# Mixed long and short products on the four quarters of the array, and one load per unit between the two stores

## The chip, the cores and the metric

The kernel runs on one core of one Trainium2 chip. The time is the device time of one execution in microseconds (us). It is given as the median of several runs. A separate execution was profiled, and every duration of an instruction below comes from that one.

## The reference

The input `x` is 32 images of 112 x 112 with 96 channels, float32. The layer is a group normalization followed by a gated depthwise 5 x 5 convolution and two residual additions:

```python
def _gn(v, G=32, eps=1e-5):
    g = v.reshape(B_, H_, W_, G, C_ // G)
    m = jnp.mean(g, axis=(1, 2, 4), keepdims=True)
    s = jnp.var(g, axis=(1, 2, 4), keepdims=True)
    return ((g - m) / jnp.sqrt(s + eps)).reshape(v.shape)

def _L0_conv_ref(x, kernel, alpha, bias):
    conv = lax.conv_general_dilated(x, kernel[:, :, None, :], (1, 1), 'SAME',
        dimension_numbers=('NHWC', 'HWIO', 'NHWC'), feature_group_count=ch)
    gate = conv * alpha[0, 0] + bias[0, 0]
    return gate * x + x

x = x + _L0_conv_ref(_gn(x), kernel, alpha, bias)
```

With g the normalized input, the output is x + g * (alpha * conv(g) + bias + 1). Each normalization group has 3 channels.

## The kernel before

**Units.** The work is cut into 64 units of one normalization group (3 channels) and 16 images. One unit is 12 jobs (4 strips of 28 rows by 3 channels), and a job holds, for each of the 16 images, 28 patches of 2 columns per half. The 128 partitions are two halves of 64. A half holds the 56 positions of a patch (28 rows by 2 columns) and 8 positions of halo. Two jobs make a pair, so a unit has 6 pairs and the program 384.

**Products.** The convolution is done as matrix products with banded weights. The array is used as four quarters of 64 x 64. A quarter is named here by its half of the partitions that it reads (upper = `half` 0, lower = `half` 1) and the half of the output that it writes (`into` 0 or 1). Each pair takes eight products in the upper quarters and eight in the lower ones. `convolve(pair)` (line 365 on) issues the upper products of this pair and the lower products of the pair before in alternation. Of each quarter's four products per pair two are long (16 images x 28 patches = 448 columns) and two are short (16 x 14 = 224 columns, the constants `LOW` and `HIGH`). All operands are float32, and the profile shows each product as two records of a weight load and a matmul.

**Averages.** For the normalization, `average_means` and `average_squares` (helper at line 329) multiply 16-column tiles by a constant matrix. They stand between the `convolve` calls of pairs 2 and 4.

**The other engines.** VectorE (DVE) runs `statistics` (bn_stats, line 230) of the unit three ahead, `first_chain` (lines 241 to 254) of the unit two ahead, and `gate` (line 268), which reads the convolved pair from PSUM and writes `t`. GpSimd (POOL) adds `t` into `x` (line 473) and makes the coefficients (lines 449 to 457). ScalarE (ACT) writes the normalized `g` (line 201) of the next unit, and scales the taps (line 183). All of these follow orders written out by hand; the engines meet at semaphores. `gate` of pair p waits for `pair_convolved`. The products of a pair wait for `pair_gated` of the pair three before, since there are three pairs of PSUM banks. The lower products of a pair wait with `half_convolved` for upper products of the same pair that write the same PSUM region first.

**Transfers.** All transfers are issued by SyncE (SP, lines 129 to 172). `x` has six slots of a unit. A unit is loaded in two chunks of six jobs and stored in two chunks. In the loop, SP issues the store of chunk c of unit u as soon as its three pairs are added (`pair_added`), and behind it the load of chunk c of unit u + 5, into the slot of unit u - 1, after waiting for that chunk's store to have landed (`x_stored`). `statistics` of a unit waits for both its chunks (`x_loaded`).

## Time and profile before

| | us |
|---|---|
| median of 3 runs (lowest, highest) | 955.96 (955.76, 956.75) |
| the profiled execution's own time | 958.07 |
| span of the profiled execution | 956.2 |
| PE busy | 919.5 (96%) |
| PE weight loads (PEld) busy | 738.9 (77%) |
| DVE busy | 889.2 (93%) |
| POOL busy | 869.6 (91%) |
| ACT busy | 662.5 (69%) |
| DMA engines' time in the queue of the loads and stores | 94.7% |

The span is the time from the first to the last instruction, and the 1.9 us to the execution's own time lie around it. The granted TensorE clock is 0.996 of full over the span. Busy time is the union of an engine's instructions. Several engines are over 90%, so the share alone does not tell which one sets the pace; the waits between them do.

### The profile page before, as it was taken

The numbers are of one execution on the slowest core, as the hardware profiler recorded it, in microseconds if no ns is written. First come the engines' busy times: TensorE is split into PE (matmuls) and PEld (weight loads), VectorE is DVE, ScalarE is ACT, GpSimd is POOL, SyncE is SP. The second block draws the span as 40 slices with busy tenths as digits, with TensorE's granted clock in tenths as the row PEclk, the third lists the DMA queues.
The fourth block names the chain that finished last, engine by engine and source line by source line (L and its number), as shares of the span: only waits on it lengthen the run. The fifth ranks groups of instructions, "written<-read, shape, count | busy, mean of one in ns | idle before, by whom it ended". The sixth has DMA issues, their size and how long they took to land.

```text
span 956.2 us, 32520 instructions
## 1 busy us (share of the span) xinstructions
PE 919.5 (96%) x13824; PEld 738.9 (77%) x13824; DVE 889.2 (93%) x1734; ACT 662.5 (69%) x1306; POOL 869.6 (91%) x716
## 2 busy tenths in 40 slices
PE   0799999999999999999999999999999999999996
PEld 0487788788888788778878888888888868878885
DVE  5799999999999999999999999999999999999953
ACT  1667767766866866876766776776786676686670
POOL 0599999999999999999999999999999999999997
PEclk9999999999999999999999999999999999999998
DMA  8869999999999999999999999999999999999745
GB/s 351 366 241 369 399 402 398 397 399 391 405 406 395 398 399 391 407 403 399 398 394 391 403 399 403 401 395 401 392 403 405 395 390 397 392 401 405 290 196 210
DMA packets 42193, 362.74 MB, mean 379 GB/s; under 512 B 5056, under 2 KB 9280, under 8 KB 9280
## 3 DMA queue, kind: packets, MB, share of 16 engines
q1 hardware_dynamic: 42048, 360.67, 94.7%
q8 instruction: 108, 1.77, 0.7%
q14 instruction: 37, 0.30, 0.1%
HBM read 184.49 MB, written 176.16 MB: 377 GB/s over the span
## 4 chain that ended last, share of the span: by engine, by line
PE 89%; DVE 3%; DMA 3%; POOL 2%; issue 1%; SPq 0%; POOLq 0%; ACT 0%; DVEq 0%
PE conv L362 87%; DMA x<-x_in 3%; PE averages L329 3%; DVE moments L230 2%; POOL x L473 2%; DVE t L268 1%; POOLq L58 0%; ACT L194 0%; DVE moments L249 0%; SPq L131 0%; DVE square_sum L254 0%; POOL newton_a L453 0%; DVE scratch L241 0%; SPq L151 0%; POOL rstd L455 0%
## 5 line engine op out<-in xcount | busy, mean ns | idle before, releaser
L362 PE MATMUL conv<-g,weights 64*64 64x448 f32 (+1 forms) x12288 | 915.3, 449 | 0.0
L362 PEld LDWEIGHTS conv<-g,weights 64*64 64x64 f32 x12288 | 701.6, 133 | 173.8 <-issue 82.5
L473 POOL TENSOR_TENSOR x<-x,t 128x896 f32<-128x896 f32 x384 | 796.7, 2106 | 34.3 <-DVE t L268 34.2
L201 ACT ACTIVATE g<-x,shift,rstd 128x336 f32<-128x336 f32 x1016 | 577.0, 662 | 242.9 <-DVE t L268 239.1
L268 DVE SCALAR_TENSOR_TENSOR t<-conv,bias_plus_one,g 128x896 f32<-128x896 f32 x384 | 433.0, 1128 | 42.5 <-PE conv L362 41.7
L230 DVE BATCH_NORM_STATS2 moments<-x 128x6 f32<-128x336 f32 x1024 | 447.5, 495 | 1.3 <-DMA x<-x_in 1.3
L329 PEld LDWEIGHTS averages<-moments,matrices 64*64 64x64 f32 x1024 | 57.8, 136 | 31.0 <-issue 19.6
L329 PE MATMUL averages<-moments,matrices 64*64 64x16 f32 x1024 | 50.1, 204 | 25.7 <-DVE moments L230 25.6
L183 ACT ACTIVATE weights<-taps,tap_scale 128x504 f32<-128x504 f32 x96 | 61.6, 712 | 0.0
L329 PEld LDWEIGHTS averages<-square_sum,matrices 64*64 64x64 f32 x512 | 42.3, 134 | 3.4 <-DVE square_sum L254 3.0
L329 PE MATMUL averages<-square_sum,matrices 64*64 64x16 f32 x512 | 35.8, 193 | 2.3 <-DVE square_sum L254 2.2
L449 POOL TENSOR_TENSOR newton_a<-minus_half_var,rstd_raw 128x16 f32<-128x16 f32 x64 | 14.2, 222 | 25.7 <-DVE rstd_raw L261 25.7
L453 POOL TENSOR_SCALAR newton_a<-newton_b 128x16 f32<-128x16 f32 x64 | 16.2, 253 | 5.6
L455 POOL TENSOR_TENSOR rstd<-newton_a,rstd_raw 128x16 f32<-128x16 f32 x64 | 14.2, 222 | 5.3
L451 POOL TENSOR_TENSOR newton_b<-newton_a,rstd_raw 128x16 f32<-128x16 f32 x64 | 14.2, 222 | 5.0
L457 POOL TENSOR_TENSOR shift<-neg_mean,rstd 128x16 f32<-128x16 f32 x64 | 14.2, 222 | 5.0
L191 ACT ACTIVATE neg_mean<-averages 128x16 f32<-128x16 f32 x64 | 10.1, 158 | 11.8 <-PE averages L329 11.8
L261 DVE RECIPROCAL rstd_raw<-std 128x16 f32<-128x16 f32 x64 | 15.1, 235 | 2.2 <-ACT std L194 2.2
L194 ACT ACTIVATE std<-averages,eps 128x16 f32<-128x16 f32 x64 | 16.8, 262 | 0.0
L192 ACT ACTIVATE minus_half_var<-averages,minus_half_eps 128x16 f32<-128x16 f32 x64 | 16.6, 259 | 0.0
L254 DVE TENSOR_REDUCE square_sum<-moments 128x16 f32<-128x64 f32 x64 | 14.1, 220 | 2.2
L249 DVE SCALAR_TENSOR_TENSOR moments<-scratch,offset 128x32 f32<-128x32 f32 x64 | 13.0, 204 | 2.2
(15 smaller groups left out, 36.9 us busy)
## 6 DMA issues: line engine op xcount, KB each, us to landing
x<-x_in SPq DMA_DIRECT2D x128, 1344.0 KB, 12.1
out<-x SPq DMA_DIRECT2D x128, 1344.0 KB, 8.9
taps<-taps_in SPq DMA_DIRECT2D x32, 252.0 KB, 11.9
matrices<-matrices_in SPq DMA_DIRECT2D x1, 64.0 KB, 8.1
masks<-masks_in SPq DMA_DIRECT2D x1, 1.5 KB, 8.2
alpha<-alpha_in SPq DMA_DIRECT2D x1, 0.5 KB, 8.4
bias<-bias_in SPq DMA_DIRECT2D x1, 0.5 KB, 9.2
```

Of the source, the lines that this page charges most:

```text
L183: last = nc.scalar.activation(blocks[:, :, :, 0:MAIN], taps[:, slot], ACT.Copy, scale=tap_scale[:, variant:variant + 1])
L192: nc.scalar.activation(minus_half_var[:], var_ps, ACT.Identity, scale=-0.5, bias=minus_half_eps[:, 0:1])
L194: nc.scalar.activation(std[:], var_ps, ACT.Sqrt, bias=eps[:, 0:1]).then_inc(std_ready, 1)
L201: last = nc.scalar.activation(g[:, u % G_SLOTS, :, b, 1:1 + PATCHES], x[:, u % X_SLOTS, :, b, :], ACT.Identity, scale=rstd[:, u % 2, b:b + ...
L230: last = nc.vector.bn_stats(moments[:, u % 2, b].rearrange("p e n -> p (e n)"), x[:, slot, :, b, :])
L261: nc.vector.reciprocal(rstd_raw[:], std[:]).then_inc(rstd_raw_ready, 1)
L268: nc.vector.scalar_tensor_tensor(t[:, pair % T_SLOTS], conv[pair % PSUM_PAIRS][:, :, :, 0:PATCHES].rearrange("p n b j -> p (n b) j"), bias ...
L329: return nc.tensor.matmul(columns[into * HALF:(into + 1) * HALF], matrices[inputs, matrix, :], values[inputs], start=start, stop=stop)
L362: return nc.tensor.matmul(conv[pair % PSUM_PAIRS][into * HALF:(into + 1) * HALF, j, :, first:last], weights[inputs, u // UNITS_PER_GROUP % ...
L449: nc.gpsimd.tensor_tensor(newton_a[:], minus_half_var[:], rstd_raw[:], ALU.mult).then_inc(pool_step, 1)
L453: nc.gpsimd.tensor_scalar(newton_a[:], newton_b[:], 1.5, None, ALU.add).then_inc(pool_step, 1)
L473: nc.gpsimd.tensor_tensor(xp, xp, tp, ALU.add).then_inc(pair_added, 1)
```

## The change

Three things change.

- The order of the sixteen products in `convolve`. Before, the four quarters get products of the same length: two rounds of long ones, then two rounds of short ones. Now the order is three stretches. In the first, quarters (upper, 0) and (lower, 0) have one long product while (upper, 1) and (lower, 1) have two short ones. In the second all four have a long one. In the third, (upper, 0) and (lower, 0) have the two short ones, and (upper, 1) and (lower, 1) a long one. The set of products is the same.
- The semaphores that go with it. `half_convolved` (two increments per pair) becomes `upper_done`, four semaphores with one increment each per pair, and each is waited for ahead of the lower product that needs it. `pair_convolved` gets two increments per pair (`LOWER_ENDS = 2`), one at the last product of each lower quarter, and whoever waits for it waits for twice the number.
- The load of a unit of `x` is one transfer with one semaphore. In the loop it is issued between the two stores of unit u, after both chunks' stores of unit u - 1 have landed.

```diff
-            def load(u, c):
+            def load(u):
                 slot, visit = u % X_SLOTS, u // X_SLOTS
                 if visit:
-                    sp.wait_ge(x_stored[slot][c], visit * 16)
-                jobs = slice(c * CHUNK_JOBS, (c + 1) * CHUNK_JOBS)
-                sp.dma_start(x[:, slot, jobs].rearrange("p n b j -> p (n b j)"),
-                             x_in[u, :, c, :]).then_inc(x_loaded[slot][c], 16)
+                    for c in range(CHUNKS):
+                        sp.wait_ge(x_stored[slot][c], visit * 16)
+                sp.dma_start(x[:, slot].rearrange("p n b j -> p (n b j)"),
+                             x_in[u].rearrange("p c m -> p (c m)")).then_inc(x_loaded[slot], 16)
...
             for u in range(UNITS):
                 ahead = u + X_SLOTS - 1
-                for c in range(CHUNKS):
-                    store(u, c)
-                    if u >= 1 and ahead < UNITS:
-                        load(ahead, c)
+                store(u, 0)
+                if u >= 1 and ahead < UNITS:
+                    load(ahead)
+                store(u, 1)
...
             def gate(u, p):
                 pair = u * PAIRS + p
-                dve.wait_ge(pair_convolved, pair + 1)
+                dve.wait_ge(pair_convolved, (pair + 1) * LOWER_ENDS)
...
                 if upper is not None:
-                    multiply(upper, 0, 0, 0, OWN, start=True)
+                    multiply(upper, 0, 0, 0, OWN, start=True).then_inc(upper_done[0][0], 1)
+                    multiply(upper, 1, 1, 0, LEFT, HIGH, 0, start=True)
                 if lower is not None:
-                    pe.wait_ge(half_convolved, 2 * lower + 1)
-                    multiply(lower, 0, 1, 1, OWN, stop=True)
+                    pe.wait_ge(upper_done[0][0], lower + 1)
+                    multiply(lower, 0, 0, 1, LEFT, at=-1)
+                    pe.wait_ge(upper_done[1][1], lower + 1)
+                    multiply(lower, 1, 1, 1, RIGHT, HIGH, 0)
                 if upper is not None:
+                    multiply(upper, 1, 1, 0, RIGHT, LOW, BLOCK + 1).then_inc(upper_done[1][1], 1)
+                if lower is not None:
+                    multiply(lower, 1, 1, 1, LEFT, LOW, BLOCK)
+
+                if upper is not None:
+                    multiply(upper, 1, 0, 0, OWN, start=True)
                     multiply(upper, 0, 1, 0, LEFT, start=True)
                 if lower is not None:
-                    multiply(lower, 0, 0, 1, LEFT, at=-1)
-
-                if upper is not None:
-                    multiply(upper, 1, 0, 0, OWN, start=True)
-                if lower is not None:
-                    pe.wait_ge(half_convolved, 2 * lower + 2)
-                    multiply(lower, 1, 1, 1, OWN)
-                if upper is not None:
-                    multiply(upper, 0, 1, 0, RIGHT, at=1).then_inc(half_convolved, 1)
-                if lower is not None:
                     multiply(lower, 0, 0, 1, RIGHT, stop=True)
+                    multiply(lower, 1, 1, 1, OWN, stop=True)
 
                 if upper is not None:
                     multiply(upper, 1, 0, 0, RIGHT, HIGH, 0)
+                    multiply(upper, 0, 1, 0, RIGHT, at=1).then_inc(upper_done[1][0], 1)
                 if lower is not None:
-                    multiply(lower, 1, 1, 1, RIGHT, HIGH, 0)
+                    pe.wait_ge(upper_done[0][1], lower + 1)
+                    multiply(lower, 1, 0, 1, LEFT, HIGH, -1)
+                    pe.wait_ge(upper_done[1][0], lower + 1)
+                    multiply(lower, 0, 1, 1, OWN, stop=True).then_inc(pair_convolved, 1)
                 if upper is not None:
-                    multiply(upper, 1, 1, 0, LEFT, HIGH, 0, start=True)
-                if lower is not None:
-                    multiply(lower, 1, 0, 1, LEFT, HIGH, -1)
-                if upper is not None:
-                    multiply(upper, 1, 0, 0, LEFT, LOW, BLOCK)
-                if lower is not None:
-                    multiply(lower, 1, 1, 1, LEFT, LOW, BLOCK, stop=True)
-                if upper is not None:
-                    multiply(upper, 1, 1, 0, RIGHT, LOW, BLOCK + 1).then_inc(half_convolved, 1)
+                    multiply(upper, 1, 0, 0, LEFT, LOW, BLOCK).then_inc(upper_done[0][1], 1)
                 if lower is not None:
                     multiply(lower, 1, 0, 1, RIGHT, LOW, BLOCK, stop=True).then_inc(pair_convolved, 1)
```

On PE, in the middle of the program, the first twelve products of one `convolve` stood like this; four more short ones, alternating in the same way, follow. conv0 is the upper pair and conv2 the lower pair; 64x16x28 is a long product and 64x16x14 a short one.

```order
L362 MATMUL conv0<-g,weights 64x16x28 [waits pair_gated]
L362 MATMUL conv2<-g,weights 64x16x28 [waits half_convolved]
L362 MATMUL conv0<-g,weights 64x16x28
L362 MATMUL conv2<-g,weights 64x16x28
L362 MATMUL conv0<-g,weights 64x16x28
L362 MATMUL conv2<-g,weights 64x16x28 [waits half_convolved]
L362 MATMUL conv0<-g,weights 64x16x28
L362 MATMUL conv2<-g,weights 64x16x28
L362 MATMUL conv0<-g,weights 64x16x14
L362 MATMUL conv2<-g,weights 64x16x14
L362 MATMUL conv0<-g,weights 64x16x14
L362 MATMUL conv2<-g,weights 64x16x14
```

The first fourteen products of a `convolve` now, with the same two pairs; two short ones follow.

```order
L360 MATMUL conv0<-g,weights 64x16x28 [waits pair_gated,g_ready,weights_ready]
L360 MATMUL conv0<-g,weights 64x16x14
L360 MATMUL conv2<-g,weights 64x16x28 [waits upper_done0_0]
L360 MATMUL conv2<-g,weights 64x16x14 [waits upper_done1_1]
L360 MATMUL conv0<-g,weights 64x16x14
L360 MATMUL conv2<-g,weights 64x16x14
L360 MATMUL conv0<-g,weights 64x16x28 x2
L360 MATMUL conv2<-g,weights 64x16x28 x2
L360 MATMUL conv0<-g,weights 64x16x14
L360 MATMUL conv0<-g,weights 64x16x28
L360 MATMUL conv2<-g,weights 64x16x14 [waits upper_done0_1]
L360 MATMUL conv2<-g,weights 64x16x28 [waits upper_done1_0]
```

The short products stood together at the end of each `convolve`; now they stand beside long ones at its start and its end, and there are four waits on upper products in place of two.

On SP, in the steady part of the loop, the transfers stood like this (128x2688 is one chunk of a unit):

```order
L138 DMA out<-x 128x2688 [waits pair_added]
L131 DMA x<-x_in 128x2688 [waits x_stored2_0]
L138 DMA out<-x 128x2688 [waits pair_added]
L131 DMA x<-x_in 128x2688 [waits x_stored2_1]
L138 DMA out<-x 128x2688 [waits pair_added]
L131 DMA x<-x_in 128x2688 [waits x_stored3_0]
```

and now (128x5376 is a whole unit):

```order
L139 DMA out<-x 128x2688 [waits pair_added]
L132 DMA x<-x_in 128x5376 [waits x_stored2_1,x_stored2_0]
L139 DMA out<-x 128x2688 [waits pair_added] x2
L132 DMA x<-x_in 128x5376 [waits x_stored3_1,x_stored3_0]
L139 DMA out<-x 128x2688 [waits pair_added]
L146 DMA taps<-taps_in 128x504 [waits weights_ready]
```

The second half of the load moved ahead of the store of the second chunk, and the first half behind the landing of the previous unit's last store.

## Rows read from the trace of the kernel before

**Rows 1.** Page, parts 1 and 3: busy time; the queue of the transfers.
```profile
PE 919.5 (96%) x13824; PEld 738.9 (77%) x13824; DVE 889.2 (93%) x1734; ACT 662.5 (69%) x1306; POOL 869.6 (91%) x716
q1 hardware_dynamic: 42048, 360.67, 94.7%
```

**Rows 2.** Waits from 60 to 860 us: us in total, times, longest us.
```profile
ACT g L201 <- DVE t L268: 215.4, 56, 5.6
POOL x L473 <- DVE t L268: 21.6, 57, 0.6
DVE t L268 <- PE conv L362: 17.7, 56, 0.4
DVE moments L230 <- DMA x<-x_in: 1.1, 2, 0.9
```

**Rows 3.** Windows: busy us (instructions) of each engine, clock, DMA share, GB/s.
```profile
core 0: us, PE busy (x) PEld busy (x) DVE busy (x) ACT busy (x) POOL busy (x), PEclk, DMA share, GB/s
500.00:514.20 14.20, 14.20 (x224) 11.56 (x219) 13.79 (x28) 11.30 (x23) 13.50 (x12) 1.00 1.01 402
```

**Rows 4.** Timeline of all engines, 500 to 530 us: start us, us, instruction.
```profile
508.28 1.13 DVE L268 SCALAR_TENSOR_TENSOR t<-conv,bias_plus_one,g 128x896 f32<-128x896 f32 x1
...
509.47 0.16 PEld L362 LDWEIGHTS conv<-g,weights 64*64 64x64 f32 x3
...
509.75 1.15 DVE L268 SCALAR_TENSOR_TENSOR t<-conv,bias_plus_one,g 128x896 f32<-128x896 f32 x1 [0.34 <-PE conv L362]
...
512.14 1.15 DVE L268 SCALAR_TENSOR_TENSOR t<-conv,bias_plus_one,g 128x896 f32<-128x896 f32 x1
...
513.78 0.22 DVE L254 TENSOR_REDUCE square_sum<-moments 128x16 f32<-128x64 f32 x1
...
514.06 0.27 PEld L329 LDWEIGHTS averages<-square_sum,matrices 64*64 64x64 f32 x3
```

**Rows 5.** Timeline of DVE, 521.5 to 531 us.
```profile
522.50 1.13 DVE L268 SCALAR_TENSOR_TENSOR t<-conv,bias_plus_one,g 128x896 f32<-128x896 f32 x1
523.94 1.15 DVE L268 SCALAR_TENSOR_TENSOR t<-conv,bias_plus_one,g 128x896 f32<-128x896 f32 x1 [0.30 <-PE conv L362]
525.00 1.32 DVE L230 BATCH_NORM_STATS2 moments<-x 128x6 f32<-128x336 f32 x3
526.33 1.15 DVE L268 SCALAR_TENSOR_TENSOR t<-conv,bias_plus_one,g 128x896 f32<-128x896 f32 x1
```

**Rows 6.** Timeline of the weight loads, 513.6 to 516 us.
```profile
514.68 0.20 PEld L362 LDWEIGHTS conv<-g,weights 64*64 64x64 f32 x4 [0.18 <-issue]
515.06 0.20 PEld L362 LDWEIGHTS conv<-g,weights 64*64 64x64 f32 x4 [0.18 <-issue]
515.43 0.20 PEld L362 LDWEIGHTS conv<-g,weights 64*64 64x64 f32 x4 [0.18 <-issue]
```

**Rows 7.** PE's groups by form, 504.9 to 509.0 us, four quarters at work: count | busy us, mean ns.
```profile
L362 PE MATMUL conv<-g,weights 64*64 64x448 f32 x32 | 3.7, 534 | 0.0
L362 PE MATMUL conv<-g,weights 64*64 64x224 f32 x28 | 2.3, 355 | 0.0
```

**Rows 8.** The same, 944.9 to 947.5 us, where only the two lower quarters work.
```profile
L362 PE MATMUL conv<-g,weights 64*64 64x448 f32 x8 | 1.9, 534 | 0.0
L362 PE MATMUL conv<-g,weights 64*64 64x224 f32 x13 | 1.7, 356 | 0.0
```

**Rows 9.** The same over the whole span.
```profile
L362 PE MATMUL conv<-g,weights 64*64 64x448 f32 x6144 | 702.8, 541 | 0.0
L362 PE MATMUL conv<-g,weights 64*64 64x224 f32 x6144 | 419.6, 356 | 0.0
```

**Rows 10.** Timeline of SP's queue, 497 to 530 us.
```profile
497.91 0.34 SPq L138 DMA_DIRECT2D out<-x  x1
...
504.09 0.34 SPq L138 DMA_DIRECT2D out<-x  x1
504.48 0.46 SPq L131 DMA_DIRECT2D x<-x_in  x1
512.10 0.34 SPq L138 DMA_DIRECT2D out<-x  x1
512.49 1.98 SPq L131 DMA_DIRECT2D x<-x_in  x1
```

**Rows 11.** Page, part 6: transfers, count, KB each, median us to landing.
```profile
x<-x_in SPq DMA_DIRECT2D x128, 1344.0 KB, 12.1
out<-x SPq DMA_DIRECT2D x128, 1344.0 KB, 8.9
```

**Rows 12.** Timelines of DVE at the two waits for a load.
```profile
482.53 1.33 DVE L230 BATCH_NORM_STATS2 moments<-x 128x6 f32<-128x336 f32 x3 [0.22 <-DMA x<-x_in]
...
767.37 1.33 DVE L230 BATCH_NORM_STATS2 moments<-x 128x6 f32<-128x336 f32 x3 [0.85 <-DMA x<-x_in]
```

More of the change, by code:

```diff
@@ L42 @@
 PSUM_PAIRS = 3
+LOWER_ENDS = 2
 OWN, LEFT, RIGHT = range(3)
@@ L96, in build @@
         offset_ps = scratch[:, 0, 0:2 * UNIT_IMAGES].rearrange("p (b e) -> p b e", e=2)
-        x_loaded = [[sem(f"x_loaded{s}_{c}") for c in range(CHUNKS)] for s in range(X_SLOTS)]
+        x_loaded = [sem(f"x_loaded{s}") for s in range(X_SLOTS)]
         x_stored = [[sem(f"x_stored{s}_{c}") for c in range(CHUNKS)] for s in range(X_SLOTS)]
@@ L115, in build @@
         g_first_ready = sem("g_first_ready")
-        half_convolved = sem("half_convolved")
+        upper_done = [[sem(f"upper_done{into}_{j}") for j in range(2)] for into in range(2)]
         half_averaged = sem("half_averaged")
@@ L146, in load_taps @@
                              taps_in[group]).then_inc(taps_loaded[group % W_SLOTS], 16)
-            for c in range(CHUNKS):
-                load(0, c)
+            load(0)
             sp.dma_start(matrices[:], matrices_in).then_inc(constants_loaded, 16)
@@ L155, in _ @@
             for u in range(1, X_SLOTS):
-                for c in range(CHUNKS):
-                    load(u, c)
+                load(u)
                 if u == 1:
@@ L161, in _ @@
                 ahead = u + X_SLOTS - 1
-                for c in range(CHUNKS):
-                    store(u, c)
-                    if u >= 1 and ahead < UNITS:
-                        load(ahead, c)
+                store(u, 0)
+                if u >= 1 and ahead < UNITS:
+                    load(ahead)
+                store(u, 1)
                 if u % 2 == 0 and u // 2 + 2 < GROUPS:
@@ L179, in scale_taps @@
                 if group >= W_SLOTS:
-                    act.wait_ge(pair_convolved, (group - W_SLOTS + 1) * UNITS_PER_GROUP * PAIRS)
+                    act.wait_ge(pair_convolved, (group - W_SLOTS + 1) * UNITS_PER_GROUP * PAIRS * LOWER_ENDS)
                 for variant in range(VARIANTS):
@@ L227, in statistics @@
                     if b == 0:
-                        for c in range(CHUNKS):
-                            dve.wait_ge(x_loaded[slot][c], (u // X_SLOTS + 1) * 16)
+                        dve.wait_ge(x_loaded[slot], (u // X_SLOTS + 1) * 16)
                     last = nc.vector.bn_stats(moments[:, u % 2, b].rearrange("p e n -> p (e n)"),
```

## The prediction

> **What bounds the kernel now.** I read the page first, then the waits of the middle of the program, then one unit in the timeline, and then SP's queue. The page shows PE, DVE and POOL all above 90% and the transfers' queue at 94.7% [rows 1], so no share names the bound. The waits from 60 to 860 us do more. DVE's gate waits for PE once in almost every unit (17.7 us in 56 times), and ACT and POOL wait for DVE, while DVE waits for a load only twice, 1.1 us in all [rows 2]. In a window as long as a unit PE has no idle time, DVE 0.4 us and POOL 0.7 us, and the DMA engines' share is 1.01 at 402 GB/s [rows 3]. A unit takes 14.19 us: the gate of its pair 0 starts at 509.75 and the next one at 523.94 [rows 4, 5].
>
> PE is therefore the first bound, but not alone. Two loops through DVE have almost no play.
> - The gate of pair 5 starts at 508.28 and ends at 509.41; the weight load that needs its bank starts at 509.47, 0.06 us later [rows 4]. Then the gate of pair 1 starts at 512.14, 2.73 us after the gate of pair 5 ended. DVE works without a stop from there to the end of the next gate of pair 5, 522.50 + 1.13 = 523.63, which is 11.49 us; the next gate of pair 1 starts 2.70 us later, at 526.33 [rows 4, 5]. 11.49 + 2.70 is the whole period of 14.19.
> - The sum of squares ends at 514.00 and the weight load that waits for it starts at 514.06 [rows 4]. That product stands at the head of the next `convolve`, and `convolve` sets when the gates can start.
>
> So a faster PE meets DVE almost at once, and a slower one, or a later signal from PE to DVE, costs nearly its full length in each unit.
>
> The transfers are the third thing near its limit. The half load issued at 512.49 needs 12.1 us in the median [rows 10, 11], so it lands near 524.6, and the statistics that need it start at 525.00 [rows 5]. Twice it came too late, by 0.22 and 0.85 us [rows 12].
>
> **The products.** The set of products is the same; each quarter keeps two long and two short ones per pair, in two records each. The long ones start every 0.375 us in a quarter: the groups of four weight loads stand at 514.68, 515.06 and 515.43 [rows 6]. The long record has a mean of 534 ns and the short one 355 ns [rows 7]. The part that is not pitch (534 - 375 = 159 ns) taken off the short one leaves a pitch of 196 ns, against 187 or 188 for half of a long one. So a pair is 4 x 0.375 + 4 x 0.196 = 2.284 us in each quarter. If mixing freed the short products of their excess, a pair would be 6 x 0.375 = 2.25 us, 0.034 us less, and 384 pairs 13 us less.
>
> Does it? The excess could come from four quarters that all want a weight load every 0.19 us. The end of the program tests this: after 944.9 us only the two lower quarters work, with half the loads per time, and the short record still has 356 ns and the long one 534 [rows 8]. The excess thus belongs to the short product itself, not to the company it keeps, and it moves with it. I take 0 us, with 13 us as the gain's bound and the same size as the loss's bound (rival 2).
>
> The Trainium skill speaks for the other side: by "TensorE: Matmul & The Clock Gate", section on LDWEIGHTS, a load takes its number of columns over 1.2 GHz, which is 53 ns for 64 (an estimate from the page). Four of them would be 213 ns, more than a short product, and the twelve loads of a mixed stretch would be 640 ns, hidden under 750. By that rule the pair would come to 2.25 us. With two quarters it would be 107 ns of loads per short product, which does not fit the row, so I weigh it low.
>
> **The order and the semaphores.** A mixed stretch is 2 x 0.375 = 0.75 us for the quarters with the long product and 4 x 0.196 = 0.784 for those with the short ones. If the quarters run independently, each has its 2.284 us per pair in any order, and the order costs 0. That they can be out of step by some hundredths is in the rows: the four loads of a group take 0.20 us together and one of them 0.13, so they start over 0.07 us [rows 6]. The offset needed is 0.034 us more. The waits on `upper_done` are each for a product of the `convolve` before; the latest of them is the second-last upper product, waited for in the third stretch, some 1.5 us later, so they cost 0. Behind a waiting weight load PE's whole stream would stand, so this would be seen at once.
>
> `pair_convolved` now needs both lower quarters' last products, where before only that of (lower, 0) counted. The later of the two ends 0 to 0.07 us after the other, by the same spread [rows 6], and could also end first (0). DVE waits for this signal at each gate of pair 0 [rows 4], so the delay enters the period: 0 to 0.07 x 60 units = 0 to 4.2 us. I take 0.01 us, since the quarters' order changes too and only one step of the spread is at stake: +0.6 us. DVE's two waits at the start of `statistics` become one, which is nothing.
>
> **The transfers.** The bytes are the same and SP issues 64 fewer transfers, of 0.3 to 0.5 us each [rows 10], on a queue that is mostly waiting: 0. What moves is the time of the load. The first half was issued right behind the first store at 504.48. Now SP waits until the store issued at 497.91 has landed, 8.9 us later in the median, at 506.8 [rows 10, 11]; queued behind this wait is only the store of 512.10, which is not held up. Then the whole unit has to come. A half took 12.1 us with all that was ahead of it, and the second half adds 1.376 MB at 402 GB/s, 3.4 us [rows 3, 11]. So it lands at or before 506.8 + 12.1 + 3.4 = 522.3 us, where the need is at 525.00 [rows 5]: 2.7 us to spare instead of 0.4. The waits of 0.22 and 0.85 us go [rows 12]: -1.1 us. Their bounds are 0 (if such a late landing exceeds 2.7 us) and -1.1, as no other gate or product waits for a load. Between two stores the queue must not run dry, as the load is issued with only one store ahead of it (3.4 us of work); an idle piece there costs nothing while the load keeps 2.7 us.
>
> **The sum.** 0 (products) + 0 (order) + 0.6 (signal) - 1.1 (loads) = -0.5 us. From the span of 956.2 that is 955.7, and 1.9 us around it give 957.6 for an execution like the profiled one, whose own time of 958.07 is 2.1 us above the median of the runs. I set the change against the median: 955.96 - 0.5 = 955.5 us. The likeliest case's own range is 953.5 to 958.
>
> **Rivals.**
> 1. Mixing frees the short products. For it: the pitch of 196 ns is above half of 375. Against it: rows 8. PE alone would give 13 us. But the loop of gate 1 to gate 5 holds 11.49 us of DVE and one `convolve`, so it shrinks by 0.034 us, and the play at the weight load (0.06 less what a signal needs) adds as much: 0.03 to 0.07 us in 60 units, 2 to 4 us, and 1.1 from the loads. Time: 951.8. Chance 0.18.
> 2. The quarters advance in step, each stretch as long as its slowest quarter. Then a pair is 0.784 + 0.75 + 0.784 = 2.318 us, 0.034 more. It decides as soon as PE cannot start one quarter's next product before another quarter's earlier one. 384 x 0.034 = 13 us if PE's own pace is all, and 9 if only the four pairs per unit of the loop count; with the loads' gain, 966. For it: the new order hands two products in a row to the same side. Against it: the profile shows all four quarters busy although the program gives each product's two records one after the other, so starts are not in the program's order now. The Trainium skill's "TensorE: Matmul & The Clock Gate", in the part on what overlaps, has matmuls strictly in program order in start and end; that would be this rival, and four loads per 0.375 us [rows 6] speak against it. Chance 0.15.
> 3. The signal is later by a good part of the spread, 0.05 us in 60 units: +3 us less 1.1, 957.9 or a little more. Chance 0.10.
> 4. The whole load comes after the need: it would have to take over 2.7 us more than worked out. At 3.0 us more every unit would wait 0.3 us on DVE, 18 us in all, 973. Against it: the DMA engines move the same bytes in the same time. Chance 0.05.
>
> **How the numbers follow.** The forecast has 0.50, and 0.02 is left for something else. The measurement can tell about 0.2% (1.9 us) from no change, so faster is below 954.05 and slower above 957.9. Of the forecast's 0.50 I put 0.14 below, 0.32 within and 0.04 above. With the rivals: faster 0.33, within 0.35, slower 0.32. The range that leaves out the slower half of rival 2, rival 4 and the edge of rival 1 is 950 to 966.
>
> **What would show it.** In the profile after: the mean of the 448-column records stays at 541 and that of the 224-column ones at 356 [rows 9], or the latter falls to about 347 (rival 1). A unit, from one gate of pair 0 to the next, stays at 14.2 us; 14.1 is rival 1, 14.35 to 14.4 rival 2, 14.25 rival 3. DVE's waits for a load between 60 and 860 us vanish; if they grow to a wait in every unit it is rival 4. The transfer of a unit lands 15 to 16 us after its issue. The forecast is wrong if DVE's wait for PE at the gate of pair 0 (0.3 us a unit) changes by more than 0.05 us.

## The result and the profile after: 5.8% slower

The changed kernel takes 1012.06 us (median of 6 runs, 1009.11 to 1018.15), against 956.67 us for the kernel before in the same comparison (955.76 to 958.32). The ratio is 1.058, with a 95% interval of 1.056 to 1.060. Ratios, here and below, leave out executions more than 1.5% above the fastest of the same kernel. The forecast of 955.5 us and its range up to 966 us were both missed.

The profiled execution took 1018.15 us. It is the slowest of the six, so its span is 60.1 us longer than that of [rows 1], where the medians differ by 55.4 us. These lines answer to [rows 1], [rows 11] and, the last two, [rows 9]; the fourth is the first line of the chain that ended last, by engine:

```profile
span 1016.3 us, 32450 instructions
PE 942.5 (93%) x13824; PEld 773.4 (76%) x13824; DVE 889.0 (87%) x1734; ACT 663.9 (65%) x1306; POOL 872.0 (86%) x716
q1 hardware_dynamic: 32832, 360.66, 93.3%
DMA 77%; PE 16%; DVE 2%; SPq 2%; POOL 1%; issue 1%; POOLq 0%; ACT 0%
x<-x_in SPq DMA_DIRECT2D x64, 2688.0 KB, 12.0
out<-x SPq DMA_DIRECT2D x128, 1344.0 KB, 14.7
L360 PE MATMUL conv<-g,weights 64*64 64x448 f32 x6144 | 933.8, 540 | 0.2 <-issue 0.2
L360 PE MATMUL conv<-g,weights 64*64 64x224 f32 x6144 | 749.6, 359 | 0.0
```

DVE, ACT and POOL have the same busy time as before, within 3 us. PE has 23 us more, although the means of its records are nearly the same (540 ns for 541, 359 for 356), so they overlap less. The bytes of the queue are the same 360.7 MB. What has turned over is the row of the stores: a store lands 14.7 us after its issue, where it took 8.9, although it is the same 1344 KB. The load that has doubled in size takes 12.0 us, no longer than half of it did before. And the chain is now 77% DMA.

The waits from 60 to 860 us, to be laid beside [rows 2] (us in total, times, longest):

```profile
ACT g L200 <- DVE t L266: 245.8, 52, 6.3
POOL x L467 <- DVE t L266: 71.6, 119, 2.0
DVE moments L228 <- DMA x<-x_in: 61.0, 42, 3.0
...
DVE t L266 <- PE conv L360: 6.3, 18, 1.0
```

DVE waited for a load twice; now it does so 42 times, 61.0 us in all. In return its wait for PE has nearly gone (6.3 us for 17.7): PE is no longer the bound. Over the whole span DVE's waits for loads are these, where they were 1.3 us before:

```profile
DVE moments L228 <- DMA x<-x_in: 69.6, 49, 3.0
```

That is 68.3 us more, less 12.6 us by which its waits for PE have shrunk (29.1 for 41.7 us): 55.7 of the 60.1 us. But a load takes only 12 us. Why is it late? SP's own waits answer that, over the whole span:

```profile
SPq L131 <- DMA out<-x: 604.0, 57, 12.7
SPq L139 <- POOL x L467: 300.6, 75, 40.4
```

L131 is the wait for the landing of the stores of unit u - 1, in front of the load of unit u + 5. SP stands there for 604 us, 10.6 us in each of 57 units. The timeline of SP's queue, to be laid beside [rows 10], shows the sequence:

```profile
81.31 0.34 SPq L132 DMA_DIRECT2D x<-x_in  x1
85.62 0.34 SPq L139 DMA_DIRECT2D out<-x  x1
...
96.28 0.34 SPq L132 DMA_DIRECT2D x<-x_in  x1
...
112.43 0.34 SPq L132 DMA_DIRECT2D x<-x_in  x1
...
497.86 0.34 SPq L132 DMA_DIRECT2D x<-x_in  x1
498.24 3.57 SPq L139 DMA_DIRECT2D out<-x  x2
512.98 0.34 SPq L132 DMA_DIRECT2D x<-x_in  x1
513.36 0.43 SPq L139 DMA_DIRECT2D out<-x  x1
...
516.85 0.33 SPq L139 DMA_DIRECT2D out<-x  x1
527.83 0.34 SPq L132 DMA_DIRECT2D x<-x_in  x1
528.21 0.43 SPq L139 DMA_DIRECT2D out<-x  x1
```

At 512.98 the whole load is issued, and at 513.36, right behind it, the last store of the unit. The next load waits for exactly this store, and goes out at 527.83. The chain of waits has the same three steps again and again:

```profile
498.24 14.66 DMA out<-x
...
512.98 0.34 SPq L132
...
513.36 14.40 DMA out<-x
...
527.83 0.34 SPq L132
...
528.21 14.35 DMA out<-x
```

This is a loop that holds no computing engine: load, store behind it, landing of the store, next load. One lap here is a store's 14.4 to 14.7 us (13.7 to 16.5 over the chain) and some 0.45 us of SP. It is as long where SP issues the store some time after the load: the store of 85.62 left 4.3 us behind the load of 81.31, and still the next load could go out only at 96.28, 15.0 us after the last. The load had landed at 93.0 and the store at 96.2. In all laps the store landed behind the load, 3.3 us in the median, which is about the 3.4 us of its 1.376 MB at 402 GB/s. So a lap is a load's 12.0 us and 3.3 to 3.4 us for the store. From 81.31 us to the last load at 944.19 us there are 56 laps, 15.41 us each, against a unit of 14.20. So the loop asks for 56 x 1.21 = 68 us more. The load of 63.78 us still landed 6.8 us before its statistics needed it. With the next ones, from that of 81.31 on, the reserve went: 5.5, 3.7, 3.2, 2.5, 1.0, 0 us, and near 171 us DVE waits for the first time. 68 less the reserve of 5.5 is 62 us, near the 60.1 us of the span.

A lap moves one load and two stores, 5.5 MB, and in every second unit 0.26 MB of taps. At the 402 GB/s of [rows 3] that takes 13.7 us, or 14.3 with the taps. So the DMA engines could do it in a unit's time, if the loop kept them supplied. The windows of one lap, 504.5 to 519.5 us, and the start of the next (columns as in [rows 3]) show where the rate is lost:

```profile
504.50:507.00 2.50, 2.50 (x47) 2.32 (x39) 2.43 (x5) 0.00 (x0) 2.25 (x5) 1.00 0.94 297
507.00:512.50 5.50, 5.04 (x76) 3.80 (x72) 3.93 (x8) 5.48 (x10) 4.99 (x4) 1.00 0.98 410
512.50:516.00 3.50, 3.18 (x52) 2.88 (x56) 3.46 (x9) 3.50 (x8) 3.02 (x2) 1.00 0.94 329
516.00:519.50 3.50, 3.50 (x55) 2.58 (x49) 3.50 (x7) 0.48 (x4) 2.91 (x3) 1.00 1.10 442
519.50:522.00 2.50, 2.50 (x42) 1.96 (x36) 2.50 (x6) 0.00 (x0) 2.17 (x7) 1.00 0.87 237
```

There are two slow stretches per lap. One is around 513 to 515.5, when the load is issued: the awaited store had just landed and little was queued, and then the load's first packets went slowly. The other is around 505 and 520, some 2 to 5 us before the load lands. The packets under way there are nearly all the load's own (they have 21504 bytes, a store's 10752), so it is the end of the load that is slow, ahead of the stores. Together they cost 2.5 x (1 - 297/402) + 3.5 x (1 - 329/402) = 1.3 us, of which the fast stretches give 0.5 back. 15.0 - 0.8 is 14.2 us. Over 60 to 860 us this makes 367 GB/s at a share of 0.98 (first line), where the kernel before had 396 at 1.00 (second):

```profile
60.00:860.00 800.00, 766.42 (x11342) 629.05 (x11338) 724.81 (x1419) 544.69 (x1076) 710.74 (x580) 1.00 0.98 367
60.00:860.00 800.00, 799.62 (x12153) 644.31 (x12149) 776.84 (x1519) 584.61 (x1156) 759.83 (x618) 1.00 1.00 396
```

The long lap and the low rate are one fact seen from two sides; the windows show where in the lap it sits, not which of them is the cause.

### The profile page after: what moved, and what is told of

Same layout as the page of the kernel before. It is cut to its first block, busy times and chain, and to the rows that moved or that the text cites. A ratio compares the mean times of both kernels' runs of the same rounds, so it can differ in the third digit from the quotient of the medians.

```text
span 1016.3 us, 32450 instructions
## 1 busy us (share of the span) xinstructions
PE 942.5 (93%) x13824; PEld 773.4 (76%) x13824; DVE 889.0 (87%) x1734; ACT 663.9 (65%) x1306; POOL 872.0 (86%) x716
## 4 chain that ended last, share of the span: by engine, by line
DMA 77%; PE 16%; DVE 2%; SPq 2%; POOL 1%; issue 1%; POOLq 0%; ACT 0%
DMA out<-x 75%; PE conv L360 15%; SPq L132 2%; DVE moments L228 1%; DMA x<-x_in 1%; DMA bias<-bias_in 1%; PE averages L327 1%; POOL x L467 1%; DVE t L266 1%; POOLq L59 0%; ACT L193 0%; SPq L152 0%; SPq L131 0%; DVE moments L247 0%; DVE square_sum L252 0%
## 5 line engine op out<-in xcount | busy, mean ns | idle before, releaser
L360 PE MATMUL conv<-g,weights 64*64 64x448 f32 (+1 forms) x12288 | 933.9, 449 | 0.2 <-issue 0.2
L360 PEld LDWEIGHTS conv<-g,weights 64*64 64x64 f32 x12288 | 724.7, 133 | 138.4 <-issue 56.4
L228 DVE BATCH_NORM_STATS2 moments<-x 128x6 f32<-128x336 f32 x1024 | 448.2, 496 | 69.8 <-DMA x<-x_in 69.6
L266 DVE SCALAR_TENSOR_TENSOR t<-conv,bias_plus_one,g 128x896 f32<-128x896 f32 x384 | 432.4, 1126 | 34.4 <-PE conv L360 29.1
L327 PEld LDWEIGHTS averages<-moments,matrices 64*64 64x64 f32 x1024 | 70.2, 136 | 35.3 <-issue 19.5
L443 POOL TENSOR_TENSOR newton_a<-minus_half_var,rstd_raw 128x16 f32<-128x16 f32 x64 | 14.4, 225 | 25.6 <-DVE rstd_raw L259 25.6
L449 POOL TENSOR_TENSOR rstd<-newton_a,rstd_raw 128x16 f32<-128x16 f32 x64 | 14.2, 221 | 5.3
L445 POOL TENSOR_TENSOR newton_b<-newton_a,rstd_raw 128x16 f32<-128x16 f32 x64 | 14.2, 221 | 5.0
## 6 DMA issues: line engine op xcount, KB each, us to landing
out<-x SPq DMA_DIRECT2D x128, 1344.0 KB, 14.7
```

Of the source, the lines that this page charges most:

```text
L228: last = nc.vector.bn_stats(moments[:, u % 2, b].rearrange("p e n -> p (e n)"), x[:, slot, :, b, :])
L266: nc.vector.scalar_tensor_tensor(t[:, pair % T_SLOTS], conv[pair % PSUM_PAIRS][:, :, :, 0:PATCHES].rearrange("p n b j -> p (n b) j"), bias ...
L327: return nc.tensor.matmul(columns[into * HALF:(into + 1) * HALF], matrices[inputs, matrix, :], values[inputs], start=start, stop=stop)
L360: return nc.tensor.matmul(conv[pair % PSUM_PAIRS][into * HALF:(into + 1) * HALF, j, :, first:last], weights[inputs, u // UNITS_PER_GROUP % ...
```

## Experiments

Each kernel below is the kernel before with the edit named, unless said otherwise. Ratios are against the kernel before on the same chip, with their 95% intervals.

### The two parts apart

**The products alone**: the new order in `convolve` and its semaphores as in the change, with the loads and stores as before.

```diff
-                dve.wait_ge(pair_convolved, pair + 1)
+                dve.wait_ge(pair_convolved, (pair + 1) * LOWER_ENDS)
...
-                    multiply(upper, 0, 0, 0, OWN, start=True)
+                    multiply(upper, 0, 0, 0, OWN, start=True).then_inc(upper_done[0][0], 1)
+                    multiply(upper, 1, 1, 0, LEFT, HIGH, 0, start=True)
...
```

> The kernel before with the new order of products and its semaphores only; the loads stay two chunks, each behind its store. Theory A (the loads cost the 55 us): 955 to 959 us, a unit of 14.20 to 14.25 us, the mean of a short record 356 to 359 ns, DVE waits for loads about 1 us in all. Theory B (the order of products costs it, the waits for loads are a consequence): about 1010 us.

959.10 us, 1.0028 [1.0018, 1.0037]. The short record has a mean of 358 ns, the long one 539. The loads are as before. The products are not what cost 5.8%, but they cost something, and I had put them at 0.

**The load alone**: products as before, `load(u)` and the loop over it as changed.

```diff
-                for c in range(CHUNKS):
-                    store(u, c)
-                    if u >= 1 and ahead < UNITS:
-                        load(ahead, c)
+                store(u, 0)
+                if u >= 1 and ahead < UNITS:
+                    load(ahead)
+                store(u, 1)
```

> The kernel before with the single load per unit between the two stores only; the products stay as before. Theory A: 1008 to 1016 us, DVE waits for loads of 60 to 70 us, units of 15.2 us. Theory B: 953 to 957 us.

1015.91 us, 1.0576 [1.0508, 1.0643]: all of the loss, and the same signs.

```profile
SPq L130 <- DMA out<-x: 590.9, 57, 12.0
```

SP waits for the landing of stores as in the changed kernel (604.0 us). The store took 14.6 us, and from 60 to 860 us DVE waited for a load 46 times, 53.5 us.

### Is it the size of the transfer, or its place?

**Two half transfers in the new place**: the same waits, then two transfers of 1344 KB back to back.

```diff
                     for c in range(CHUNKS):
                         sp.wait_ge(x_stored[slot][c], visit * 16)
+                for c in range(2):
+                    jobs = slice(c * JOBS // 2, (c + 1) * JOBS // 2)
+                    cols = slice(c * JOBS * JOB // 2, (c + 1) * JOBS * JOB // 2)
+                    sp.dma_start(x[:, slot, jobs].rearrange("p n b j -> p (n b j)"),
+                                 x_in[u].rearrange("p c m -> p (c m)")[:, cols]).then_inc(x_loaded[slot], 16)
```

> As the run with the single load alone, but the load is two transfers of 10752 bytes per partition, issued one behind the other at the same place, after the same two waits. Theory A1 (a packet of 21504 bytes loses more time than two of 10752): the DMA time per unit falls back to about 14.0 us and the time to 956 to 965. Theory A2 (SP waits for the landing of the last store, then the load and the next last store follow in series, so a round trip is added to a unit's transfers): unchanged, 1005 to 1015 us.

1011.86 us, 1.0579 [1.0539, 1.0619]. In the window from 60 to 860 us (columns as above) the rate is that of the changed kernel:

```profile
60.00:860.00 800.00, 767.81 (x11360) 518.37 (x11357) 725.39 (x1418) 544.06 (x1076) 712.14 (x581) 1.00 0.97 367
```

So neither the number of transfers nor the size of their packets (10752 B here, 21504 B in the one large load) is the cause.

**Each half waits for its own chunk's store only**: both still in the one place between the two stores. The first half goes out at once, the second after the landing of the last store of unit u - 1.

```diff
                 for c in range(2):
+                    if visit:
+                        sp.wait_ge(x_stored[slot][c], visit * 16)
                     jobs = slice(c * JOBS // 2, (c + 1) * JOBS // 2)
```

> As the run with two halves at one place, but each half waits only for its own chunk's store, so the first half is issued at once behind the first store, and the second half after the landing of the last store, ahead of the second store. Theory A1: the same as the run with two halves, 956 to 965 us. Theory A2: the queue has 1.3 MB more in it during the wait, so no round trip shows: near 956 us, while the run with two halves stays over 1000.

955.88 us, 0.9993 [0.9983, 1.0002]: the whole loss is gone by one wait's moving from ahead of the first half to behind it. Its window and SP's wait for a landing:

```profile
60.00:860.00 800.00, 800.00 (x12173) 649.23 (x12169) 777.84 (x1522) 583.75 (x1156) 760.46 (x619) 1.00 1.01 397
```

```profile
SPq L133 <- DMA out<-x: 233.8, 57, 5.8
```

SP still waits for a landing in every unit, 4.1 us of it. But while it does, half a load is queued behind that store, and behind the landing comes only the other half. A store lands in 9.5 us in the median, the rate is 397 GB/s, and DVE has no wait for a load from 60 to 860 us. The median mixes two kinds of store. The awaited one, the second of each unit, takes 8.3 us in the kernel before, 11.3 here and 14.8 in the changed kernel (medians of the landings from 60 to 860 us). So it is later here too, but early enough.

**The wait alone**: the kernel before with its loads in their old places, but each half load waits for both stores of the unit before.

```diff
-                    sp.wait_ge(x_stored[slot][c], visit * 16)
+                    for chunk in range(CHUNKS):
+                        sp.wait_ge(x_stored[slot][chunk], visit * 16)
```

> The kernel before, places and halves kept, but the first half's load waits, as the second one does, for both stores of the unit before, so it is issued about 2 us later. Theory Q: only half a load stands ahead of the store of the second chunk, the ring is broken, 956 to 962 us, with some more waits for loads since the half loads come later. Rival W: the queue runs low at the same wait as in the changed kernel, so most of the loss comes, 990 us or more.

956.56 us, 0.9997 [0.9987, 1.0007].

```profile
SPq L130 <- DMA out<-x: 95.1, 57, 2.8
```

SP waits for the same landing as in the changed kernel, once per unit, and it costs nothing. The store lands in 8.8 us (the awaited one in 8.3); no whole load stands between its issue and that of the store before. In these kernels the loss came only with both together: the wait for a store's landing, and a whole load ahead of that store. A whole load ahead of the store without the wait was not run, as the slot that it fills has to be free.

**How near the edge**: a quarter of the load (3 of 12 jobs) early, the other 9 behind the landing.

```diff
                 if visit:
+                    sp.wait_ge(x_stored[slot][0], visit * 16)
+                sp.dma_start(x[:, slot, 0:3].rearrange("p n b j -> p (n b j)"),
+                             x_in[u].rearrange("p c m -> p (c m)")[:, 0:3 * JOB]).then_inc(x_loaded[slot], 16)
+                if visit:
+                    sp.wait_ge(x_stored[slot][1], visit * 16)
+                sp.dma_start(x[:, slot, 3:].rearrange("p n b j -> p (n b j)"),
+                             x_in[u].rearrange("p c m -> p (c m)")[:, 3 * JOB:]).then_inc(x_loaded[slot], 16)
```

> As the run with two halves and their own waits, but only a quarter of the unit (3 of 12 jobs) goes at once behind the first store; the other three quarters wait for the landing of the last store. Theory S (what counts is how much is queued while SP waits for a landing: one store of 1.4 MB was too little, a store and a half load enough): in between, 958 to 1000 us, with some DVE waits for loads. Rival R (it is enough that anything of the load goes early): 956 us. Rival T (only the transfer that waits for the landing counts, as its store stands behind it): still about 1010 us.

Ten executions gave 955.48 to 978.34 us, scattered over the whole stretch, with a median of 966.34. Its ratio (1.0017, 0.9997 to 1.0038) describes only the better part of these, and I go by the scatter. The profiled execution (974.59 us) holds both courses of this one program. Its windows ahead of 384 us and behind 500:

```profile
100.00:384.00 284.00, 284.00 (x4326) 231.42 (x4321) 276.10 (x541) 207.39 (x411) 270.28 (x221) 1.00 1.01 398
500.00:784.00 284.00, 278.88 (x4122) 191.11 (x4118) 263.60 (x515) 198.87 (x394) 258.51 (x210) 0.99 1.00 380
```

and SP's timeline in each (L130 is the quarter, L134 the three quarters):

```profile
260.92 0.34 SPq L141 DMA_DIRECT2D out<-x  x1
261.31 0.43 SPq L130 DMA_DIRECT2D x<-x_in  x1
264.58 0.33 SPq L134 DMA_DIRECT2D x<-x_in  x1
...
607.72 0.34 SPq L141 DMA_DIRECT2D out<-x  x1
608.11 0.43 SPq L130 DMA_DIRECT2D x<-x_in  x1
618.26 0.33 SPq L134 DMA_DIRECT2D x<-x_in  x1
618.64 3.87 SPq L141 DMA_DIRECT2D out<-x  x2
```

In the good course SP waits 2.8 us for the landing and both loads are issued well before the last store, that of 268.92. In the bad one it waits 9.7 us, and the large load goes out right ahead of the store that the next one will wait for. In between the awaited store's time grew from 9.8 us (the one of 254.74) over 11.5 (368.31) to 15.5 (483.99), and the loads' reserve went from over 5 us to nothing; after that it stayed there to the end of the loop. So this kernel slides into the loop in some executions, and a quarter of a load in reserve is at its edge. What starts the slide was not found.

**The other side**: each half load one store earlier than in the kernel before.

```diff
-                ahead = u + X_SLOTS - 1
-                for c in range(CHUNKS):
-                    store(u, c)
-                    if u >= 1 and ahead < UNITS:
-                        load(ahead, c)
+                ahead = u + X_SLOTS
+                store(u, 0)
+                if 1 <= u and ahead - 1 < UNITS:
+                    load(ahead - 1, 1)
+                store(u, 1)
+                if ahead < UNITS:
+                    load(ahead, 0)
```

> The kernel before, but each half load is issued one store earlier, as soon as the store whose slot it takes can have landed: the first half of unit u + 6 behind the last store of unit u, the second half of unit u + 5 behind the first store of unit u. Each half is ordered by its own chunk's store, never more than half a unit stands before a store. Theory Q: the loads land 6 to 8 us before they are needed instead of 0.8, DVE waits for loads vanish, 955 to 956 us, at most 1 us under the kernel before. A rival (SP's wait of 1 to 2 us ahead of each load holds a store back): 957 to 965 us.

956.17 us, 0.9991 [0.9982, 1.0000]. The loads now land some 7 us before they are needed, DVE waits for none from 60 to 860 us, and the unit is still 14.2 us. The late loads of the kernel before [rows 12] were worth 0.2% at most, by the lower end of the interval.

### Does a queue of its own help the store?

If the store is late only because it stands behind the load in one queue, loads from another engine's queue would leave it its 5 to 9 us. ACT can issue them too. In all three kernels SP keeps the stores and ACT waits for both landings and issues the whole load, in three places of its round.

```diff
+                for c in range(CHUNKS):
+                    act.wait_ge(x_stored[slot][c], visit * 16)
+                act.dma_start(x[:, slot].rearrange("p n b j -> p (n b j)"),
+                              x_in[u].rearrange("p c m -> p (c m)")).then_inc(x_loaded[slot], 16)
```

Ahead of the normalization:

> As the run with the single load alone, but the loads of the loop are issued by ACT, ahead of its normalization of the next unit, after the same two waits; SP issues only stores and taps. Theory Q (a store issued behind a whole load in one queue lands only after it, and the next load waits for that landing, so load and store follow each other in a ring of 15 us): in a queue of its own the store lands in 5 to 9 us instead of 14.6, the loads come in time, 955 to 962 us. Rival W (the wait for a landing with little queued is what costs, whatever the queue): about 1000 us or more.

1463.69 us, 1.5288 [1.5262, 1.5315]. ACT waited up to 15 us for the landing with the whole normalization behind it, and a unit took 23 us. PE then stood idle for stretches of up to 8 us, and its mean granted clock was 0.86, so PE was slower as well. I had put the wait where it holds up what the unit needs. This says nothing of queues, for the expectation's theory or for its rival.

Behind the normalization, ahead of the root:

> As the run with the loads issued by ACT, but behind ACT's normalization of the next unit, so that ACT, which waits for the landing of the last store, is about as late as that landing anyway (about 0.9 us of waiting in place of 12). Theory Q (the ring of load and store in one queue): the stores have a queue of their own and land in 5 to 12 us, the whole load lands 12 us after its issue, 955 to 965 us. Rival W (a wait for a landing with little queued): about 1000 us.

1027.85 us, 1.0738 [1.0722, 1.0753]. Neither range of the expectation came out: stores land in 6.7 us and the loads 9 us early, so no load is late, but ACT waits here too, and DVE and POOL behind it.

```profile
ACT neg_mean L187 <- DMA out<-x: 93.8, 48, 3.3
```

At the very end of the round:

> As the run with the loads behind ACT's normalization, but at the very end of ACT's round, behind the root of the variance and the scaling of the taps, where ACT waits for DVE anyway; in the run before, ACT's wait of 1.5 to 3.3 us for the landing stood ahead of that root and held up DVE and POOL. The load still is whole (2688 KB) and still waits for both stores of the unit before. Theory Q (the ring is load and store in one queue): no engine waits for a load, stores land in 5 to 9 us, a unit takes 14.2 us, 955 to 958 us. Rival W (the wait for a landing, or the whole load, costs by itself): 1000 us or more, as in the run with the loads of SP.

981.18 us, 1.0259 [1.0239, 1.0278]. Neither range of the expectation came out. DVE waits for no load, but ACT waits for landings ahead of its next normalization, as the last line shows:

```profile
out<-x SPq DMA_DIRECT2D x128, 1344.0 KB, 10.7
x<-x_in ACTq DMA_DIRECT2D x58, 2688.0 KB, 13.5
ACT g L197 <- DMA out<-x: 156.2, 34, 7.1
```

The first row is the store: faster than behind the load (14.7 us), but far from free of it: 10.7 us in a queue that holds stores alone, where it took 8.9 before with half loads in its own. The awaited store takes 12.3 us here, for 8.3 before and 14.8 in the changed kernel. So only part of its lateness is the place in the queue. The Trainium skill, "DMA: Bandwidth & Descriptors", in the sections on queues, rings and completion order and on issuing engines, has the queues of SP and ACT as rings on the same 16 DMA engines, which take packets from them in turn. The 10.7 us agree with that. How the 14.7 us divide between order and sharing stays open, as ACT's waits changed the times of issue as well.

### The products and their signal

**The later signal alone**: the old order of products, with `pair_convolved` counted at the last products of both lower quarters.

```diff
-                dve.wait_ge(pair_convolved, pair + 1)
+                dve.wait_ge(pair_convolved, (pair + 1) * LOWER_ENDS)
...
-                    multiply(lower, 1, 1, 1, LEFT, LOW, BLOCK, stop=True)
+                    multiply(lower, 1, 1, 1, LEFT, LOW, BLOCK, stop=True).then_inc(pair_convolved, 1)
```

> The kernel before with one more increment per pair at the last product of the quarter (lower, 1) and all waits for twice the number; products and loads as before. If the 2.5 us of the run with the new products alone come from the later signal: 958 to 959.5 us, a unit of 14.22 us. If they come from the order of the products: 956 to 957 us, 14.20 us.

956.82 us, 1.0001 [0.9992, 1.0011]. No cost can be told, to within 0.1%. So the 0.28% of the first experiment belong to the order of the products, with its waits on `upper_done`, which were not tried apart. In that experiment the median distance between the gates of pair 0 and pair 1, where products of the averages stand among those of `convolve`, is 2.425 us for 2.394 before, and 63 times 0.031 is 2.0 us of 2.5. A `convolve` without averages is as long as before, 2.30 us from its first weight load to the next one's in both traces. So the quarters do not advance in step there, which would make it 0.034 us longer (rival 2). What makes the stretch with averages longer was not found.

**The changed kernel with each half's own wait**: the new products, and the loads of the experiment that lost nothing.

> The changed kernel with its new products, but its load in two halves, each with its own chunk's wait, at the changed place. If the two parts of the change add up: 955.9 + 2.5 = 958.4 us. If the new products are part of what sets off the late loads: over 965 us.

957.57 us, 1.0006 [0.9996, 1.0015]. With one wait moved the changed kernel is again within what can be told from the kernel before. The two parts nearly add up: 0.9993 x 1.0028 is 1.0021, a little above the upper end of the interval.

No kernel was clearly faster than the one before. The two best, half waits and half loads earlier, are within 0.1% of it.

## Why the prediction was wrong, step by step

- **What bounds the kernel.** PE with DVE at its heels, and transfers with no reserve: borne out. Loads 7 us early bring nothing that can be told, and of the 69.6 us for which DVE waits for loads in the changed kernel nearly all shows in the span.
- **The products, 0 us.** That mixing frees nothing was right: the short record has 359 ns in the changed kernel for 356 [rows 9], where rival 1 needed 347, and the long one has 540. The rule that stood beside it, of the Trainium skill's "TensorE: Matmul & The Clock Gate", section on LDWEIGHTS, is not borne out here either: by it the short product's pitch would have been freed.
- **The order, 0 us.** Missed by its size: 2.5 us. The argument that the quarters run independently holds for a `convolve` by itself and was not worked out for the stretch with averages among the products. It is a fifth of rival 2's 13 us, and in a `convolve` without averages that rival's mechanism is not at work.
- **The signal, +0.6 us.** Neither confirmed nor refuted: measured alone it is 0.0 us with an interval of about 1 us to either side, which includes 0.6.
- **The wait.** This is the step that failed: "queued behind this wait is only the store of 512.10, which is not held up". That store is indeed not issued later. But it lands later, because the load goes out just ahead of it, and its landing is what the next load waits for. I followed the wait to what is queued behind it and stopped there, with the store's latency fixed at the 8.9 us of [rows 11]. That median was taken with half loads ahead of the stores, and the change doubled what stands ahead of one of them. The 8.9 us were an output of the old order and not a property of the store. Of the store that is waited for, 8.3 us became 14.8.
- **The load's landing, 522.3 us.** From its issue 12.1 + 3.4 = 15.5 us was too much; 12.0 were measured. Its issue at 506.8 is what was wrong: it drifts later from unit to unit. One unit worked out by itself, from rows of a kernel that this loop does not bound, cannot show that, but the numbers for it were there. The store behind the load lands no earlier than the load, so by my own 15.5 us the next load could not go out within a unit of 14.2. By the measured rows it is 12.0 + 3.4 = 15.4, against laps of 15.41. The reserve of 0.4 us that the prediction began from was read from a median too: in the trace that half load landed 1.0 us before its statistics.
- **"The DMA engines move the same bytes in the same time."** Wrong: 367 GB/s for 396. The sentence takes them to be always supplied at the old rate, and in the loop they are not. "An idle piece there costs nothing while the load keeps 2.7 us" is its other form: the lost time comes in each lap, and after six units the whole reserve, at first 6.8 us, was gone.
- **Rival 4** named what happened, a load that is late in every unit. I gave it 0.05 on the strength of that sentence about the DMA engines, and a price of 18 us from a lateness that was chosen and not worked out (0.3 us a unit). It was 1.2 us a unit.
- **The gain of 1.1 us** from earlier landings: not to be told from none where nothing is late (0.9993 and 0.9991, or 0.7 and 0.9 us, with intervals that reach 1.0002 and 1.0000).

What stays open. Why the rate falls to 237 to 330 GB/s at the start and the end of a load, and not in the kernel before, which has twice as many loads and stores in turn and 378 to 427 GB/s in the four windows from 504.5 to 518.5 us. The 16 DMA engines' landings of one transfer lie 3.5 to 3.7 us apart before and 2.6 us in the changed kernel (medians), so the engines may come to the change of direction together. That is an observation and was not tested.

## What to carry to other kernels

When a transfer waits for another's landing, draw the loop of the transfers alone: what is issued ahead of the awaited one, when it lands with that ahead of it, and what then goes out. Compare its lap with the period of the computing engines over two or three rounds; a latency read in the old order must not be put into the new one. Keep something queued beyond the point where the issuing engine waits: half a load was enough here, a quarter was not reliably, and with none the change cost 5.8%.

## What the hardware showed that I had not expected

- A queue that is 98% busy moved 367 GB/s, and one that is 100% busy 396, with the same bytes. The share of busy time doesn't tell the rate; the GB/s column does. Within one lap there are windows of 442 and of 237 GB/s.
- The same program took from 955.5 to 978.3 us, and one execution went from 398 to 380 GB/s midway. The lower rate went with a store that was issued right behind the large load, the higher one with a store issued 4 us after it.
- Stores alone in their queue took 10.7 us in the median beside whole loads in the other, and the awaited ones 12.3.
- Packets of twice the size (21504 for 10752 bytes) changed nothing that these runs can tell: 1.0576 with one load, 1.0579 with two halves.
